# A gather of 64 rows instead of 128 in each head, with the other 64 rows fetched one by one by SyncE

## What was changed

Unit 5 is added to the units whose place 15 isn't gathered as a whole. GpSimd gathers its first 64 rows, into the buffer of the single rows, and SyncE fetches the other 64 with single transfers. The address row of that unit holds 64 addresses, and the semaphore of its single rows counts 64 transfers. The order of SyncE's fetches in a head is unit 3, unit 5, unit 7.

```diff
-FAR = (3, 7)
+FAR = (3, 5, 7)
+SHARED = 5
+SHARED_ROWS = 64
         def gathered(n, t):
-            return n * (TOPK - (t in SETS)) * 16 + TOPK * 16
+            return n * (TOPK - (t in SETS and t != SHARED)) * 16 + TOPK * 16
+        def far_from(i):
+            return SHARED_ROWS if SETS[i] == SHARED else 0
...
-                    sp.dma_start(far_row[0:1, i, :], far_at[:, i:i + 1]).then_inc(far_row_dma[i], 16)
+                    sp.dma_start(far_row[0:1, i, far_from(i):P], far_at[far_from(i):P, i:i + 1]).then_inc(far_row_dma[i], 16)
...
-                for q in range(0, P, LOADED):
+                for q in range(far_from(i), P, LOADED):
...
+                if t == SHARED and not first:
+                    pool.indirect_dma_start(
+                        out=far[0:SHARED_ROWS, SETS.index(t), :], out_offset=None, in_=table,
+                        in_offset=bass.IndirectOffsetOnAxis(ap=idx[0:SHARED_ROWS, t, FAR_ROW:TOPK], axis=0)) \
+                        .then_inc(rows_dma[t], 16)
...
-                    dve.wait_ge(far_dma[SETS.index(t)], P * 16)
+                    dve.wait_ge(far_dma[SETS.index(t)], (P - far_from(SETS.index(t))) * 16)
```

## The computation

```python
q = (x @ Wq).reshape(b, n, HEADS, DIM) * DIM ** (-0.5)
kv_scores, indices = _pk(x, Wq_pk, pk_keys)              # 16 of 16384 rows a token and head
ind = indices + offsets[None, None, :, None]
k = jnp.einsum('bnhk,bnhkd->bnhd', kv_scores, keys_table[ind])
v = jnp.einsum('bnhk,bnhkd->bnhd', kv_scores, values_table[ind])
sim = jnp.einsum('bihd,bjhd->bhij', q, k)
sim = jnp.where(causal, sim, neg)
attn = jax.nn.softmax(sim, axis=-1)
out = jnp.einsum('bhij,bjhd->bhid', attn, v)
return out.transpose(0, 2, 1, 3).reshape(b, n, HEADS * DIM) @ Wo
```

## Where the time went without the edit

| what | before |
|---|---|
| time, median of 3 runs | 15,411.51 us |
| the profiled execution: its time / its span | 15,412.58 us / 15,410.7 us |
| GpSimd busy | 7608.2 us, 49% |
| VectorE busy | 7154.4 us, 46% |
| TensorE matmul / weight load busy | 5733.0 us, 37% / 4597.4 us, 30% |
| ScalarE busy | 3060.3 us, 20% |
| granted TensorE clock, mean | 0.664 |
| data moved | 1099.21 MB, 71 GB/s |
| chain that ended last, by engine | another core or an unknown queue 27%, issue 21%, VectorE 18%, ScalarE's issuing 12%, SyncE's issuing 8% |

### Profiler output for the unedited kernel

How to read it: one execution, slowest core, us unless ns; L and a number is a source line. 1 busy time by engine, 2 the same in 40 slices (tenths; PEclk the granted TensorE clock), 3 DMA queues, 4 the chain that set the end, 5 groups by cost and what they waited for, 6 DMA issues and landing times.

```text
span 15410.7 us, 173608 instructions
## 1 busy us (share of the span) xinstructions
PE 5733.0 (37%) x23108; PEld 4597.4 (30%) x23108; DVE 7154.4 (46%) x42780; ACT 3060.3 (20%) x9770; POOL 7608.2 (49%) x8020
## 2 busy tenths in 40 slices
PE   4333333333333333333333333333333333333333
PEld 3232223323232232233323223223223222232233
DVE  6444444444444444444444444444444444444443
ACT  2111121212112122121121211212112112111111
POOL 4545445454454544445444454444544445445554
PEclk6666666666666666666666666666666666666666
DMA  2222222222222222222222222222222222222222
GB/s 77 72 69 74 70 74 71 68 73 70 72 71 69 73 69 72 71 71 72 70 71 71 71 72 70 70 71 71 71 71 71 71 70 72 71 72 76 73 72 67
DMA packets 481291, 1099.21 MB, mean 71 GB/s; under 512 B 180864, under 2 KB 222720, under 8 KB 479968
## 3 DMA queue, kind: packets, MB, share of 16 engines
q0 software_dynamic: 384144, 1049.48, 23.7%
q1 hardware_dynamic: 70752, 31.47, 0.8%
q10 hardware_dynamic: 25200, 8.33, 0.3%
HBM read 1084.36 MB, written 4.19 MB: 71 GB/s over the span
## 4 chain that ended last, share of the span: by engine, by line
another core or an unknown queue 27%; issue 21%; DVE 18%; ACTq 12%; SPq 8%; ACT 7%; PE 6%; DVEq 0%; DMA 0%
ACTq L478 10%; SPq L291 7%; DVE hot L993 3%; ACT diag L432 3%; DVE ps_v L915 2%; PE ps_o L704 2%; DVE sidx L947 2%; ACTq L473 2%; PE ps_p L695 1%; ACT prob L441 1%; DVE side L944 1%; SPq L286 1%; DVE edge L844 1%; DVE cand L967 1%
## 5 line engine op out<-in xcount | busy, mean ns | idle before, releaser
L342 POOL DMA_INDIRECT ring<-in_table,idx x8003 | 7606.7, 950 | 7738.8 <-issue 5671.7
L695 PE MATMUL ps_p<-ident,prob 128*128 128x128 f32 x2304 | 580.4, 407 | 7418.8 <-ACT prob L441 6154.7
L695 PEld LDWEIGHTS ps_p<-ident,prob 128*128 128x128 f32 x2304 | 395.0, 205 | 7616.4 <-issue 4235.4
L651 PE MATMUL ps_w<-ring,diag 128*128 128x256 f32 x8192 | 2206.5, 431 | 0.1
L651 PEld LDWEIGHTS ps_w<-ring,diag 128*128 128x128 f32 x8192 | 1789.3, 224 | 292.6 <-issue 4.8
L915 DVE SCALAR_TENSOR_TENSOR ps_v<-ring,wgt,ps_v 128x256 f32<-128x256 f32 x3072 | 1480.8, 482 | 471.3 <-remote 217.1
L993 DVE SCALAR_TENSOR_TENSOR hot<-rank,posf,cand 128x54 f32<-128x54 f32 x8192 | 1647.4, 271 | 11.7 <-issue 11.0
L441 ACT ACTIVATE prob<-ps_s,nmax 128x128 f32<-128x128 f32 (+7 forms) x512 | 377.6, 737 | 4871.0 <-issue 3591.5
L1055 DVE SCALAR_TENSOR_TENSOR acc<-ps_o,rz,acc 128x128 f32 (+1 forms) x512 | 179.7, 351 | 2344.4 <-remote 1588.7
L432 ACT ACTIVATE diag<-ident,wgt 128x128 f32<-128x128 f32 x4096 | 1252.9, 394 | 0.0
L704 PEld LDWEIGHTS ps_o<-probT,kv 128*128 128x128 f32 x4608 | 934.5, 292 | 185.3 <-ACT probT L449 120.2
(11 more groups left out here) (119 smaller groups left out, 8495.1 us busy)
## 6 DMA issues: line engine op xcount, KB each, us to landing
far<-in_table SPq DMA_DIRECT2D x16128, 1.0 KB
far<-in_table ACTq DMA_DIRECT2D x8064, 1.0 KB
ring<-in_table,idx POOLq DMA_INDIRECT x8003
xin<-in_x SPq DMA_DIRECT2D x8, 512.0 KB
mask<-in_adj SPq DMA_DIRECT2D x1, 4096.0 KB, 14.7
out_x<-acc SPq DMA_DIRECT2D x64, 64.0 KB
far_row<-far_at SPq DMA_DIRECT2D x126, 0.5 KB
far_row<-far_at ACTq DMA_DIRECT2D x63, 0.5 KB
```

Source lines behind the costliest of these rows:

```text
L342: pool.indirect_dma_start(out=ring[:, t % RING, k, :], out_offset=None, in_=table, in_offset=bass.IndirectOffsetOnAxis(ap=idx[:, t, k:k + ...
L651: ins = nc.tensor.matmul(pw_ps, diag[:, k, :], ring[:, t % RING, k, :], start=(k == 0), stop=(k == PE_ROWS - 1))
L695: ins = nc.tensor.transpose(ps_p[:, c, (j % 4) * P:(j % 4 + 1) * P], prob[:, j * P:(j + 1) * P], ident[:])
```

## Expected

The prediction took GpSimd's gather pace (8003 x 1.917 us) as the bound, with SyncE becoming the pace after the change: 15,411 + 63 x (250.5 - 238) = about 16,200 us, range 15,820 to 16,480 us.

## Timing with the edit

New time over old: 1.0454, so slower.

The changed kernel takes 16,112.28 us (median of 8 runs, 16,093.59 to 16,128.0), against 15,410.54 us of the kernel before beside it (median of 8 runs): the ratio is 1.0454, with a 95% interval of 1.0443 to 1.0466. That is 702 us, or 11.1 us in each of the 63 heads that changed.

The account below looks back on a forecast made before the run.

Parts of the forecast that it names:

- SyncE becomes the pace: SyncE, each head: 202.5 us of work plus 45 and 3 us added is 250.5 us; chance of slower 0.87.
- The terms of that sum: SyncE's head: 202.5 us of present work, 45 us for 64 transfers at 0.70 us, 3 us for the address row.
- The low end: Whole kernel: about 15,860 us if SyncE's transfers take 0.59 us each, as in their quickest stretch.
- What slows SyncE's transfers: SyncE's transfers, 0.59 to 0.84 us each: the slow stretches are those in which ScalarE fetches too.
- The room on SyncE: SyncE, each head: about 202.5 of 238.45 us worked, 36 us free, against 41 to 57 us added.
- What the change saves: GpSimd's gathers: one of 125 halved saves at best half of 1.917 us a head, 60 us in all.
- The other side: SyncE's transfers take 0.5 us or less with more in hand, fitting 36 us: about 15,350 us; chance of faster 0.09.

## Review

### Why the time grew, and where the prediction was right or wrong

The main cause is SyncE's added single transfers. They made SyncE the engine that sets the pace: a head went from 238.45 us to 249.96 us in its timeline, 11.5 us, and 11.1 us a head is what the kernel lost (702 us in 63 heads). The two parts of the change were run apart:

| place 15 of unit 5 | without SyncE's 64 transfers | with them |
|---|---|---|
| gather of 128 rows | 1 (the kernel before) | 1.0464 (1.0446 to 1.0481) |
| gather of 64 rows | 0.999 (0.9981 to 1.0) | 1.0454 (1.0443 to 1.0466), the change |

- **SyncE becomes the pace: right.** The prediction took 202.5 us of work in a head of 238.45 us, added 48 us for 64 transfers and an address row, and came to 250.5 us a head and 16,200 us in all. Measured were 249.96 us and 16,112 us. After the change SyncE has no gap over 2.9 us in a head, and VectorE's wait for the single rows is 697.9 us in all where it was 109.9 us. The Trainium skill, "Perfetto Trace Analysis", section "What "DMA-bound" means", lists the sequencer that issues the transfers among the things that can bind a kernel, seen by a track that is solid with DMA slices. The trace agrees, with 237.76 us of fetches in 249.96 us.
- **The terms of that sum: partly compensating.** The sum had 241.5 us of fetches, 9 us of address rows and no gaps; measured were 237.76 us of fetches, 8.9 us of address rows and 3.3 us of gaps. The fetch of 64, put at 0.70 us a transfer, took 50.70 us, which is 0.79 us each, and the long fetch of unit 7 fell from 107.10 to 94.61 us. That the sum agrees with the measured head to 0.5 us is in part luck. The gathers may leave more of each longer head free of gathered rows, which would shorten the fetch of unit 7, but no run tested that. The low end that the prediction gave, 15,860 us at 0.59 us a transfer, was added up wrong: 202.5 + 64 x 0.59 + 3 = 243.3 us a head gives about 15,740 us in the same way.
- **What slows SyncE's transfers: wrong.** The prediction put the slow stretches down to ScalarE's own single transfers. With those taken out of the changed kernel SyncE still needed 254 us a head and the time was 16,208 us. With 4 gathers of 128 rows a unit in place of 15 or 16, a fetch of 128 rows took 54 to 55 us instead of 92 to 95 us. In the trace after, SyncE started 18 transfers in 5.46 us while next to nothing else moved (4 GB/s), and 10 in 15.52 us while gathered rows did (107 GB/s): 0.30 against 1.55 us. So the gathers slow the single transfers. Whether their rows do it or GpSimd's instructions isn't shown, as no run took one away without the other. One place of the trace speaks for the rows: for 2.1 us after the end of a unit's last gather SyncE started no transfer, though GpSimd ran no other gather. The Trainium skill, "DMA: Bandwidth & Descriptors", section "Issuing engines are not separate DMA queues", says that transfers started by ScalarE, SyncE or GpSimd run on the same 16 DMA engines and interleave. The five-fold difference just told fits that. Which shared part holds SyncE is open, as these engines were busy for only 37% of the slow stretch.
- **The room on SyncE: not all of it can be used.** The prediction counted all of the 36 us without a transfer in a head as free. With 96 rows gathered and 32 fetched, the new fetch took 25.12 us and its address row 3 us, and the kernel was already 0.83% slower (interval 0.66% to 1.0%). SyncE had 6.0 us of gaps left in a head of 240.49 us, and its other two fetches took 200.29 us, where they took 196.52 us before. Where those 0.83% are lost is open.
- **What the change saves: wrong, and too large.** The prediction took the gathers' pace, 1.917 us each with the idle time ahead of them, for the bound, and half of that for half the rows: 60 us. It isn't part of the 16,200 us, but of the faster time that the prediction gave as its other side. Gathering 64 rows without any transfers in their place saved 0 to 0.19%, at most 29 us. Three errors lie in it. That the gathers' busy and idle time add up to nearly the span (15,345 of 15,411 us) holds for any engine whose work is spread over the span, and doesn't show which one bounds. A gather of 64 rows holds GpSimd for 903 ns and one of 128 rows for 946 ns, so its time on GpSimd goes by the instruction and hardly by the row. And the idle time isn't part of each gather: within a unit it is 0.30 us ahead of each, and some 5,400 of the 7,739 us lie ahead of the first gathers of the units, which wait for new addresses and for a buffer of the ring. One whole gather less was worth 68 us (0.27% to 0.61%), 1.08 us a head, about the 1.25 us from one gather to the next.
- **The other side, that transfers become quicker with more of them in hand: didn't happen.** They took 0.74 us each (237.76 us for 320), not the 0.5 us that it needed.

### What to carry to other kernels

An engine that starts transfers and shows no busy time can still be full: read its timeline for one period, add up its fetches and its gaps, and compare the sum with what a change adds before moving work to it. Price a cut of an instruction by how its duration goes with its size and not by the share of a total that counts idle time in: here half the rows of a gather cost GpSimd 903 ns and all of them 946 ns. Where two parts of a change are priced apart, run them apart: the table of four kernels above settled what the profile's chain couldn't, which gave SyncE 8% of the kernel before and 52% of one that takes the same time.

### What the runs showed of the hardware

The pace at which SyncE starts transfers of 1 KB isn't set by its own program alone: 0.30 us each beside 4 GB/s of other traffic, 1.55 us each beside 107 GB/s, although the DMA engines were busy only 37% of that stretch. It isn't the transfer instruction alone that stretches. SyncE's instructions on the line of the transfers in the trace after (duration ns: min/median/max):

```profile
L297 SPq MOVE far<-in_table x20160: 2/29/1477, 359.5 to 16096.6; - x200
L297 SPq DMA_DIRECT2D far<-in_table x20160: 2/225/1486, 359.6 to 16096.6; - x200
```

The register move ahead of each transfer, 29 ns in the median, takes up to 1477 ns too. What holds it is open; no run isolated it.
